# Cross attention: the seventh and eighth fold pair side by side, the four first score tiles behind them

## The diff under test

Pair 7 follows pair 6 at once, in banks 2 and 5 instead of 3 and 4, and waits for the low halves of pairs 0 to 4 instead of those of pairs 0 to 6. All four score tiles come behind both pairs. The third tile, which lies in bank 2, now waits for all 16 low halves as the fourth does. ScalarE and VectorE do their parts in the matching order: both evictions, and then the four softmaxes. The initial folds, ahead of the first turn, use the same banks and waits.

```diff
--- before.py
+++ after.py
@@ -358,8 +358,8 @@
         S_BANK, T_BANK, M_BANK = (0, 1, 2, 5), (3, 4), (6, 7)
         O_BANK = (6, 7)
         A, B2, C = (0, 1), (2, 5), (3, 4)
-        FOLD_BANK = (A, B2, C, A, B2, C, C, C)
-        FOLD_AFTER = {3: 2, 4: 4, 5: 6, 6: 12, 7: 14}
+        FOLD_BANK = (A, B2, C, A, B2, C, C, B2)
+        FOLD_AFTER = {3: 2, 4: 4, 5: 6, 6: 12, 7: 10}
 
         once, cleared = s.sem("once"), s.sem("cleared")
         q_loaded, v_loaded = s.count("q_loaded", 16), s.count("v_loaded", 16 * HT)
@@ -556,7 +556,7 @@
                 mm.then_inc(scores_ready.sem, 1)
 
             def first_scores(t, ahead, i):
-                pe.wait_ge(fold_lo.sem, fold_lo.at(t, 2 * PAIRS * ahead + (8, 8, 12, 16)[i]))
+                pe.wait_ge(fold_lo.sem, fold_lo.at(t, 2 * PAIRS * ahead + (8, 8, 16, 16)[i]))
                 if i == 0:
                     pe.wait_ge(Tlo_done.sem, Tlo_done.at(t, GB * ahead + 1))
                 score_tile(0, i)
@@ -631,11 +631,9 @@
                 out_half(t, 0)
                 if more:
                     fold_pair(t, 1, 6)
-                    first_scores(t, 1, 0)
-                    first_scores(t, 1, 1)
                     fold_pair(t, 1, 7)
-                    first_scores(t, 1, 2)
-                    first_scores(t, 1, 3)
+                    for i in range(TILES):
+                        first_scores(t, 1, i)
                 out_half(t, 1)
 
             pe.sem_inc(o_ready.sem, 2)
@@ -732,15 +730,8 @@
                 low_out(t, 0)
                 if more:
                     low_fold(t, 1, 6)
-                    row_max(t, GB, 0)
-                    row_max(t, GB, 1)
-                    invert(t, GB, 0)
                     low_fold(t, 1, 7)
-                    invert(t, GB, 1)
-                    row_max(t, GB, 2)
-                    row_max(t, GB, 3)
-                    invert(t, GB, 2)
-                    invert(t, GB, 3)
+                    softmax(t, GB)
                 else:
                     w_low(dve, range(9, 15, 2))
                 low_out(t, 1)
@@ -820,11 +811,9 @@
                 high_out(t, 0)
                 if more:
                     high_fold(t, 1, 6)
-                    exps(t, GB, 0)
-                    exps(t, GB, 1)
                     high_fold(t, 1, 7)
-                    exps(t, GB, 2)
-                    exps(t, GB, 3)
+                    for i in range(TILES):
+                        exps(t, GB, i)
                     high_n(t, GB)
                     high_T(t, GB + 2)
                 else:
```

## The program it belongs to

```python
def _L0_xattn_ref(x, context, ln_gamma, ln_beta, w_q, w_kv, w_out, b_out, gate):
    xn = _layernorm(x, ln_gamma, ln_beta)
    q = (xn @ w_q).reshape(B, SQ, NUM_HEADS, DIM_HEAD)        # 64, 32, 16, 64
    k, v = jnp.split(context @ w_kv, 2, axis=-1)              # reshaped to 64, 257, 16, 64
    scores = jnp.einsum('bqhd,bkhd->bhqk', q * SCALE, k)
    attn = jax.nn.softmax(scores, axis=-1)
    out = jnp.einsum('bhqk,bkhd->bqhd', attn, v).reshape(B, SQ, INNER)
    return (out @ w_out + b_out) * jnp.tanh(gate[0])
```

## Baseline

| what | value |
|---|---|
| time, median of three | 1937.47 us |
| time of the profiled execution | 1935.26 us |
| its span, first to last instruction | 1933.5 us |
| TensorE matmuls busy (PE) | 1869.3 us, 97% of the span |
| VectorE, ScalarE, GpSimd busy | 54%, 35%, 29% |
| mean granted TensorE clock | 0.989 of full speed |
| one high half of a fold bank (ScalarE, L789), mean | 602 ns |
| one low half of a fold bank (VectorE, L688), mean | 682 ns |

### Its profile

One profiled execution on the slowest core, in us unless ns is written; L12 is line 12 of the kernel. 1 busy time (PEld: TensorE's weight loads), 2 busy tenths in 40 slices (PEclk: granted clock), 3 DMA queues, 4 the chain that ended last, 5 costly groups with the idle time before them and its releaser, 6 DMA issues. The chain is left out here.

```text
span 1933.5 us, 36622 instructions
## 1 busy us (share of the span) xinstructions
PE 1869.3 (97%) x14096; PEld 1611.8 (83%) x14096; DVE 1039.6 (54%) x2015; ACT 667.4 (35%) x1356; POOL 558.1 (29%) x546
## 2 busy tenths in 40 slices
PE   6989999999999999999999999599999999999999
PEld 4868888988988898898889889488888788888887
DVE  6614555455455545545554554478889863333322
ACT  3234444444444444444444444231111231111111
POOL 3015335433533543453354345331112000000000
PEclk9989999999999999999999999799999999999999
DMA  7323313322331332233132224623333041001000
GB/s 242 129 80 93 89 54 109 93 70 76 99 97 54 109 88 75 76 98 98 55 109 86 73 80 131 181 78 99 98 114 111 31 150 42 24 23 43 13 31 22
DMA packets 166629, 165.65 MB, mean 86 GB/s; under 512 B 8688, under 2 KB 123888, under 8 KB 166576
## 3 DMA queue, kind: packets, MB, share of 16 engines
q1 hardware_dynamic: 162144, 156.27, 26.7%
q10 hardware_dynamic: 4432, 8.65, 1.2%
HBM read 131.08 MB, written 33.82 MB: 85 GB/s over the span
## 5 line engine op out<-in xcount | busy, mean ns | idle before, releaser
L497 POOL TENSOR_TENSOR x_prob<-x_prob,x_share 128x256 f32<-128x256 f32 x256 | 157.0, 613 | 621.6 <-DVE x_share L664 614.3
L82 PE MATMUL x_ps<-w_cT_hi,w_space_hi 128*128 128x258 f32 x1024 | 299.2, 292 | 5.8 <-DVE w_space_lo L688 5.8
L83 PE MATMUL x_ps<-w_cT_lo,w_space_hi 128*128 128x258 f32 x1024 | 290.2, 283 | 0.0
L84 PE MATMUL x_ps<-w_cT_hi,w_space_lo 128*128 128x258 f32 x1024 | 288.9, 282 | 0.0
L681 DVE COPY x_mix<-x_ps 128x512 f32<-128x512 f32 x256 | 176.1, 688 | 115.2 <-PE x_ps L84 115.1
L688 DVE TENSOR_TENSOR w_space_lo<-x_ps,w_space_hi 128x512 fp32r<-128x512 f32 x256 | 162.5, 682 | 99.6 <-ACT w_space_hi L789 67.2
L82 PE MATMUL x_ps<-x_pT_hi,x_cn_hi 128*128 128x512 f32 x512 | 208.1, 406 | 1.5 <-DVE x_mix L681 1.5
L778 ACT ACTIVATE x_prob<-x_ps,x_negmax 128x257 f32<-128x257 f32 x256 | 121.9, 476 | 240.1 <-DVE x_negmax L659 240.1
L82 PEld LDWEIGHTS x_ps<-w_cT_hi,w_space_hi 128*128 128x128 f32 x1024 | 193.9, 189 | 12.7 <-DVE w_space_lo L688 8.9
L84 PE MATMUL x_ps<-x_pT_hi,x_cn_lo 128*128 128x512 f32 x512 | 201.3, 393 | 0.0
L83 PE MATMUL x_ps<-x_pT_lo,x_cn_hi 128*128 128x512 f32 x512 | 199.7, 390 | 0.0
(11 more groups left out here) (205 smaller groups left out, 3550.1 us busy)
## 6 DMA issues: line engine op xcount, KB each, us to landing
e_raw_T<-ctx_T SPq DMA_DIRECT2D x64, 514.0 KB, 4.0
e_raw_n<-ctx_nat SPq DMA_DIRECT2D x64, 512.0 KB, 3.6
q<-q_q ACTq DMA_DIRECT2D x16, 512.0 KB, 2.8
e_q<-q SPq DMA_DIRECT2D x16, 512.0 KB, 4.1
o_hi<-x_o_hi SPq DMA_DIRECT2D x32, 256.0 KB, 2.6
o_lo<-x_o_lo SPq DMA_DIRECT2D x32, 256.0 KB, 3.1
a_oT_hi<-o_hi SPq DMA_DIRECT2D x16, 512.0 KB, 4.3
a_oT_lo<-o_lo SPq DMA_DIRECT2D x16, 512.0 KB, 5.6
```

The lines of the kernel that those rows point to most:

```text
L82: pe.matmul(out, lhs[0], rhs[0], start=start, stop=False)
L83: pe.matmul(out, lhs[0], rhs[1], start=False, stop=False)
L84: return pe.matmul(out, lhs[1], rhs[0], start=False, stop=stop)
L497: pool.tensor_tensor(prob[:, i, 0:KT * P], prob[:, i, 0:KT * P], share[:, i:i + 1].to_broadcast([P, KT * P]), ALU.mult)\
```

## Measured

Change in run time: -1.1%.

| | before | after |
|---|---|---|
| time, median (of 4 runs each) | 1937.51 us | 1916.80 us |
| ratio, 95% interval | | 0.9893 (0.9874 to 0.9911) |
| profiled execution: time, span | 1935.26, 1933.5 us | 1916.39, 1914.6 us |
| pair 6 to the second half of the output, one turn | 8.95 us | 7.95 us |
| seventh initial pair to the first transposes | 12.31 us | 9.44 us |

A forecast was written before the change was run, and what follows sets the result against it. TensorE, 97% busy, was taken to bound the kernel. Fifteen turns at 1.02 us less give 15.3 us, the initial folds about 2.0 us more, 17 us in sum: 1920 us, range 1915 to 1931, with 0.80 for faster by over 0.5%.

The forecast's parts named there:

- The price of a turn: Pair 6 to the second half of the output: new order takes 7.93 us instead of 8.95, 1.02 us less, wait included.
- The slack: Third tile at a turn's end: the eighth pair's low half comes some 0.6 us before the tile starts, at about 824.9.
- The feared queue of four softmaxes: Softmaxes behind the eighth pair's eviction: next transposes waiting over 1.5 us a turn would mean near 1945 us; slower 0.04.
- the initial one: Initial folds before the first turn: the eighth pair no longer waits for the seventh, about 2.0 us less.
- the forecast of 17.3: Whole kernel's gain: 15.3 us from fifteen turns and about 2.0 us before the first, written there as 17 us.

## Review

### Why the prediction was right, and where its sizes were off

**The main cause.** The eighth fold pair no longer stands behind an eviction. At every turn's end TensorE, which sets the kernel's time, now runs both pairs in one piece and the four score tiles in one piece. The stretch from the seventh pair's start to the second half of the output takes 7.95 us in place of 8.95 us. Between the first transposes and the last matmuls of the cross attention the two traces differ by 1074.0 - 1059.0 = 15.0 us, which is 15 turns of 1.00 us. Another 2.9 us come from the same pair in the initial folds: from the seventh initial pair to the first transposes the kernel took 12.31 us before and 9.44 us after.

**It takes both halves of the change.** With the new order and the old banks the kernel took 1965.5 us, 1.44% more than before, because the eighth pair waited 2.02 us a turn for the seventh's eviction. With the new banks and the old order it took 1969.2 us in its one run, because the third tile waited 2.02 us a turn for the eighth pair, whose bank it then needs. The order puts two tiles between that eviction and its first reader, and the banks let the pair start.

**The price of a turn was right.** The prediction added up TensorE starts: a pair behind a pair 0.90 us, a tile behind a tile 1.44 us, 7.93 us in all. That counted the wait and the changes between unlike matmuls together. They are different things: with the first tile put between the pairs again, and another bank so that nothing waits, the stretch took 8.32 us and the kernel 1923.7 us. So 0.63 us of a turn are the wait of 0.38 us before the fourth tile with what surrounds it, and 0.37 us are two changes between folds (64 rows of the array) and tiles (128 rows) that fell away. By the Trainium skill (TensorEngine Tiling (Array Packing), Key Properties) a change of the array's tiling mode drains TensorE. The rows fit that, in that the second matmul after a change comes 0.22 us behind the first where 0.12 us is usual inside a tile. They do not single the mode out: in the kernel before, the same step was 0.23 us behind the wait between the third and the fourth tile (827.28 to 827.51), where the mode stays.

**The slack was right.** The prediction left 0.6 us between the eighth pair's low half and the third tile. In the turn read after the change the halves were there at 811.53 us and the third tile began at 812.19 us, 0.66 us later, and in no turn did a tile wait for them. The feared queue of four softmaxes behind the eighth pair's eviction did no harm either: their last probabilities were ready 2.5 us ahead of the transposes.

**The term that was mis-sized is the initial one.** The gain ahead of the first turn was put at 2.0 us, the wait alone, and measured 2.87 us. With the eighth initial pair alone put back behind the seventh's eviction, the part from the seventh initial pair to the first transposes took 12.30 us again. The missing 0.9 us has two sources. About 0.25 us, as an estimate, comes with such a wait at full clock too: inside a turn, with the new order and the old banks, a wait of 2.02 us lengthened the stretch by 10.21 - 7.95 = 2.26 us. The rest, some 0.6 us by the same estimate, is the clock: before the change the granted clock stood at 0.50 of full speed, the lower of its two levels (1.2 GHz of 2.4), through the wait, the pair behind it and the first matmuls of the tiles; after the change the full clock was back within 1.2 us of the first tile's start. Three traces with that wait have 12.2 to 12.3 us for this part, three without it 9.4 to 9.5 us. The prediction priced this wait by its length.

**The rest.** The seventh initial pair started 0.8 us earlier in the trace after, which is not the change's doing: it lies ahead of everything that was changed, and over the six traces that start lies between 139.6 and 142.7 us. With it, 15.0 + 2.9 + 0.8 = 18.7 us of the 18.9 us between the spans are told. The measured 20.7 us is 3.4 us above the forecast of 17.3; its interval, 17.2 to 24.4 us, holds both the forecast and the spans' 18.9 us, so that no cause is claimed for what is left.

### What to carry to other kernels

Where a bank is written, evicted and written again, look for the place at which enough other work of the same engine stands between the write and its first reader, and choose the bank so that the write can start there; either half alone may cost more than the kernel left as it was (here 28 and 32 us more). Price a reordering on TensorE by the starts of like neighbours (fold behind fold, tile behind tile), since a wait in a bracket shows only part: here 0.38 us of 1.00. A wait of some 2 us is dearer than it reads: here 2.26 us at full clock, and 1.2 to 1.5 us more where the clock fell behind it.

### What the runs showed of the hardware that was not expected

Waits of 2.02 us inside a turn, between dense matmuls at full clock, were followed by a fall of the granted clock to 0.5 in some turns and left it alone in others. With the new order and the old banks the clock fell in 7 of 15 turns, with the new banks and the old order in 9 of 15. Each fall lengthened the stretch from the seventh pair to the second half of the output by 1.2 to 1.5 us (for instance 11.73 us against 10.21 us, and 11.83 us against 10.40 us). Waits of 0.38 us, in the kernel before, never did so: its granted clock is 1.00 in every window of 10 us from 160 to 1190 us. What decides between two turns with the same wait was not tried.
